# A matrix exponential taken from the head of a two-layer kernel and spread over the first row maxima of its attention

### Which function is being tuned?

```python
xn = layernorm(x)
# attention: 16 heads of 16 columns
q, k, v = split(xn @ c_attn_w + c_attn_b)
weights = softmax(causal(q @ k.T / 4))          # the kernel takes each row's maximum first
# mixture of experts
z = layernorm(xn) * ln_g + ln_b
abel = gelu(z @ abel_w + abel_b)
logits = z @ gate_w_moe + gate_b_moe            # top 2 of 8 experts
rot = expm(gens[0]) @ expm(gens[1]) @ expm(gens[2])     # three 256 x 256 generators
nonabel = moe(z) @ rot
g = sigmoid(concat(abel, nonabel) @ mix_w + mix_b)
y = xn + abel * (1 - g) + nonabel * g
```

### What was edited?

Stages 1 and 2 become one, so there are five. x and its normalized rows are held in two halves, one for each batch; the first chunks need the first half alone. The second half's statistics are computed between the first chunks, and the first normalization of a chunk moves from DVE to ACT. The second norm's variance is worked out from the first one's instead of from new statistics. The generators' norms come in chunk 1, their scaling in chunk 2, the series' terms 10, 9 and 8 around the routing, and the rest of the series, the transposes and two squarings are placed between the units of the first maxima. The remaining squarings and the product follow the maxima. The zeros written to `expert_in` move from stage 1 to the attention's head, and group 0's columns of q and k are loaded after chunk 3 instead of after the routing. The loads of the experts' first weights, whose SBUF lies over that of the generators, wait for the product.

```diff
+SPLIT = 8
+TWICE = 2
 # sync: loads and stores
-            n = NT // 4
-            for c in range(4):
-                sp.dma_start(X[:, c * n:(c + 1) * n, :], x_t[:, c * n:(c + 1) * n, :]).then_inc(s_x, 16)
-            sp.dma_start(ga[:, :, :, :], gens.rearrange("g (k p) n -> p g k n", p=P)).then_inc(s_g, 16)
-            sp.dma_start(gt[:, :, :, :], gens_t.rearrange("g (k p) n -> p g k n", p=P)).then_inc(s_g, 16)
+            sp.dma_start(X0[:, :, :], x_t[:, 0:NT // 2, :]).then_inc(s_x[0], 16)
...
-            sp.wait_ge(s_zero, 2)
-            for c in range(NBLK // 8):
-                sp.dma_start(rows(xs_d)[:, c * 8:(c + 1) * 8, :], zero[:, :].rearrange("p (t n) -> p t n", n=D)).then_inc(s_zd, 16)
-            stage_end(sp, 1)
+            sp.dma_start(ga[:, :, :, :], gens.rearrange("g (k p) n -> p g k n", p=P)).then_inc(s_g, 16)
+            sp.dma_start(gt[:, :, :, :], gens_t.rearrange("g (k p) n -> p g k n", p=P)).then_inc(s_g, 16)
+            sp.dma_start(X1[:, :, :], x_t[:, NT // 2:, :]).then_inc(s_x[1], 16)
...
+            for b in range(B):
+                with sp.Fori(0, CPB) as c:
...
+                if b == 0:
+                    sp.wait_ge(s_xrd, 16 * CPB)
+                    sp.wait_ge(s_qd, 64 * (CPB + 1))
+                    load_group(0, 0)
...
+            load_group(1, 1)
             load_v(0)
-            load_group(0, 0)
-            load_group(1, 1)
...
+            sp.wait_ge(s_zero, 2)
+            for c in range(NBLK // 8):
+                sp.dma_start(rows(xs_d)[:, c * 8:(c + 1) * 8, :], zero[:, :, :].broadcast_to([P, 8, D])).then_inc(s_zd, 16)
+            for qc in range(CPB):
+                store_max(0, 0, qc)
+            sp.wait_ge(s_rw, KD + 2)
             for e in range(E):
                 sp.dma_start(W1[:, e, :, :], w1[e, :, :].rearrange("(k p) f -> p k f", p=P)).then_inc(s_ew, 16)
-            for qc in range(CPB):
-                store_max(0, 0, qc)
 # scalar, in the chunks
+            first_norm(0)
             second_norm(0)
             for n in range(NC):
...
                 if n + 1 < NC:
+                    first_norm(n + 1)
                     second_norm(n + 1)
-                if n:
-                    abel_gate(n - 1)
...
                 act.activation(ABc[:, :, :], ps[:, 0:4, 0:D], ACT.Gelu).then_inc(s_ac, 1)
+                if n:
+                    abel_gate(n - 1)
+                if n in (1, 2):
+                    deviation(1, n - 1)
+                if n == 0:
+                    act.wait_ge(s_g, 32)
+                    act.activation(gb[:, :, :, :], ga[:, :, :, :], ACT.Abs).then_inc(s_nrm, 1)
+                if n == 2:
+                    act.wait_ge(s_nrm, 3)
+                    act.activation(gb[:, :, :, :], gt[:, :, :, :], ACT.Copy, scale=nrm[:, 1:2]).then_inc(s_scaled, 1)
+                    act.activation(er[:, :, :, :], ga[:, :, :, :], ACT.Copy, scale=nrm[:, 1:2]).then_inc(s_scaled, 1)
 # vector, in the chunks
+            moments(0)
+            first_scale(0)
+            second_scale(0)
...
+                if n == 1:
+                    norm_scale()
...
+            for n in range(NC):
+                evict(n)
+                if n < 3:
+                    (moments, first_scale, second_scale)[n](1)
 # vector, after the first maxima
             ring(0, None, 0, FIRST_PLAN)
+            dve.wait_ge(s_fev, 2)
+            dv.link(dve.tensor_tensor(rwp, rot[:, :, :], mixw[:, 1:2, :].broadcast_to([P, KD, D]), ALU.mult))
+            dv.link(dve.tensor_reduce(rwc, rwp, AX.X, ALU.add))
+            for k in range(KD):
+                dve.tensor_scalar(rwd[:, k, :], idf[:, :], rwc[:, k:k + 1], None, ALU.mult).then_inc(s_rw, 1)
 # tensor, the pieces
+            def horner(k, g):
+
+                b = 4 + g
+                if k < TAYLOR:
+                    pe.wait_ge(s_hev, (TAYLOR - 1 - k) * NROT + g + 1)
+                for m in range(KD):
+                    mm(half(b, m), idb[:, :], kid[:, k - 1, m, :], True, False)
...
+                            last = mm(half(b, m), gb[:, g, j, m * P:(m + 1) * P], er[:, g, j, :], False, j == KD - 1)
+                last.then_inc(s_hor, 1)
...
+            def square(i, g):
+
+                b = 4 + 2 * (g % 2)
+                pe.wait_ge(s_sqe, i * (2 * NROT) + (6, 4, 8)[g])
+                for m in range(KD):
+                    for j in range(KD):
+                        mm(half(b, m), et[:, g, j, m * P:(m + 1) * P], er[:, g, j, :], j == 0, j == KD - 1)
+                for m in range(KD):
+                    for j in range(KD):
+                        last = mm(half(b + 1, m), er[:, g, j, m * P:(m + 1) * P], et[:, g, j, :], j == 0, j == KD - 1)
+                last.then_inc(s_sqp, 1)
...
 # tensor, after the chunks
+            for k in (TAYLOR, TAYLOR - 1):
+                for g in range(NROT):
+                    horner(k, g)
...
-            mm(ps[:, 6, 0:NT * E], tri[:, :], both)
-            mm(ps[:, 7, 0:NT * E], ones_s[:, :], both).then_inc(s_cnt, 1)
-            stage_end(pe, 2)
+            mm(ps[:, 0, 0:NT * E], tri[:, :], both)
+            mm(ps[:, 1, 0:NT * E], ones_s[:, :], both).then_inc(s_cnt, 1)
+            for k in range(TAYLOR - 2, SPLIT - 1, -1):
+                for g in range(NROT):
+                    horner(k, g)
+            stage_end(pe, 1)
 # tensor, the first maxima
+                r, done = 0, 0
+                for step, u in enumerate(plan):
+                    while done < len(between) and done * (len(plan) - 4) < (step - 1) * len(between):
+                        work, args = between[done]
+                        work(*args)
+                        done += 1
...
+            series = [(horner, (k, g)) for k in range(SPLIT - 1, 0, -1) for g in range(NROT)]
+            series += [(mirror, (g,)) for g in range(NROT)] + [(first_square, (0,)), (square, (0, 1)), (square, (0, 2))]
+            series += [(square, (i, g)) for i in range(1, TWICE) for g in range(NROT)]
+            attention(None, 0, 0, FIRST_PLAN, 1, 192, series)
+            squares()
+            rotation()
+            pe.wait_ge(s_stack, 2)
```

More of the change, by code:

```diff
@@ L280, in build @@
         nri = sb("nri", [P, 8], I32, at=m1)
+        X1 = sb("X1", [P, NT // 2, D], at=m1)
+        XN1 = sb("XN1", [P, NT // 2, D], at=m1)
+        XN0 = sb("XN0", [P, NT // 2, D], at=m1)
+        X0 = sb("X0", [P, NT // 2, D], at=m1)
+        st = sb("st", [P, NT, 6], at=m1)
+        sm = sb("sm", [P, 12, NT], at=m1)
         wqkv = sb("wqkv", [P, KD, 3 * D], at=m1)
@@ L331, in build @@
         mn = sb("mn", [P, CPB, HG * TPC], at=m2)
+        sb("gap", [P, 56], at=m2)
+        qk0 = sb("qk0", [P, 2, HG, S], BF16, at=m2)
+        qk1 = sb("qk1", [P, 2, HG, S], BF16, at=m2)
+        vg = sb("vg", [P, 2, QT, HG, 32], at=m2)
+        vl = sb("vl", [P, QT, GR], at=m2)
+        Pt = sb("Pt", [P, PRING, CH], at=m2)
         n3 = sb("n3", [HG * TPC, CPB, 3, P], BF16, at=m2)
         nr = sb("nr", [HG * TPC, P], at=m2)
+        zero = sb("zero", [P, 1, D], at=m2)
+        qs, ks = [[t[:, w, :, :] for t in (qk0, qk1)] for w in range(2)]
         m2.close()
@@ L409, in build @@
         c_dve, c_act, c_pool, s_const = sem("c_dve"), sem("c_act"), sem("c_pool"), sem("s_const")
-        s_x, s_w, s_g = sem("s_x"), sem("s_w"), sem("s_g")
+        s_x, s_w, s_g = [sem(f"s_x{i}") for i in range(2)], sem("s_w"), sem("s_g")
         s_nrm, s_scaled = sem("s_nrm"), sem("s_scaled")
@@ new lines, in _, with load_stack @@
+            sp.dma_start(ga[:, :, :, :], gens.rearrange("g (k p) n -> p g k n", p=P)).then_inc(s_g, 16)
+            sp.dma_start(gt[:, :, :, :], gens_t.rearrange("g (k p) n -> p g k n", p=P)).then_inc(s_g, 16)
+            sp.dma_start(X1[:, :, :], x_t[:, NT // 2:, :]).then_inc(s_x[1], 16)
+            def load_stack(g, par, w, part):
+                half = slice(part * (S // 2), (part + 1) * (S // 2))
+                for c in range(len(QPART)):
+                    src = qk_d[(QPART, KPART)[w][c], w, ds(g * GR, GR), half].rearrange("(h d) t -> d h t", h=HG)
+                    sp.dma_start((qs, ks)[w][par][c * HS:(c + 1) * HS, :, half], src).then_inc(s_qk[par][part], 16)
@@ new lines, in load_rest, with load_group @@
+            def load_rest(g, par):
+                load_stack(g, par, 1, 0)
+                load_stack(g, par, 0, 1)
+                load_stack(g, par, 1, 1)
+            def load_group(g, par):
+                load_stack(g, par, 0, 0)
+                load_rest(g, par)
+            for b in range(B):
+                with sp.Fori(0, CPB) as c:
+                    n = c + b * CPB
+                    sp.wait_ge(s_x2h, n + 1)
+                    sp.dma_start(rows(x2_d)[:, ds(n * TPC, TPC), :], x2h[:, :, :]).then_inc(s_x2d, 16)
+                    for m in range(4):
+                        sp.wait_ge(s_q3, n * 4 + (m + 1 + 1))
+                        dst = qk_d[:, m // 2, :, :].rearrange("a r t -> r a t")[
```

(225 more changed lines are left out.)

162 lines of the change are left out of this document (66 added, 96 removed).

### What does the profiler show before the change?

One profiled execution on the slowest core, in us unless ns is written; L12 is line 12 of the kernel. 1 busy time (PEld: TensorE's weight loads), 2 busy tenths in 40 slices (PEclk: granted clock), 3 DMA queues, 4 the chain that ended last, 5 costly groups with the idle time before them and its releaser, 6 DMA issues.

```text
span 3270.1 us, 45199 instructions
## 1 busy us (share of the span) xinstructions
PE 2865.6 (88%) x14018; PEld 1320.2 (40%) x14055; DVE 2167.0 (66%) x3006; ACT 1420.8 (43%) x2463; POOL 1267.8 (39%) x1424
## 2 busy tenths in 40 slices
PE   6895798988988989869999999678899899999986
PEld 5662133333332333236666666563222233223222
DVE  3577876866866767022222222564999999999997
ACT  2341055655655656812122211435445445545442
POOL 1143012112212212210000000744888888898885
PEclk9997588988999989979999999888899999998978
DMA  6166413133132220041111111740000000000000
GB/s 206 52 213 161 152 28 61 28 59 55 34 58 38 51 48 24 19 135 32 32 30 32 32 31 26 224 152 7 1 14 20 1 20 20 1 20 14 1 13 20
DMA packets 175061, 176.60 MB, mean 54 GB/s; under 512 B 50674, under 2 KB 151541, under 8 KB 174749
## 3 DMA queue, kind: packets, MB, share of 16 engines
q1 hardware_dynamic: 168732, 157.52, 18.9%
q0 software_dynamic: 6144, 16.82, 1.6%
HBM read 100.46 MB, written 73.83 MB: 53 GB/s over the span
## 4 chain that ended last, share of the span: by engine, by line
PE 54%; DVE 18%; POOL 10%; issue 9%; ACT 4%; DMA 3%; SPq 1%; POOLq 0%; DVEq 0%; ACTq 0%; PEldq 0%
PE ps L1679 50%; DVE hh L1645 6%; DVE mp L1421 6%; POOL Ch L907 5%; DVE ps L1632 2%; PE ps L1887 2%; POOL yg L806 2%; DMA ks<-qk_parts 1%; ACT Pt L1029 1%; DVE tl L1622 1%; DVE q L1333 1%; SPq L529 1%; PE ps L1843 1%; SPq L620 1%; ACT dA L1209 1%
## 5 line engine op out<-in xcount | busy, mean ns | idle before, releaser
L1421 DVE TENSOR_REDUCE mp<-ps 128x1 f32<-128x1024 f32 (+7 forms) x768 | 669.4, 909 | 245.3 <-PE ps L1679 234.2
L1029 ACT ACTIVATE Pt<-ps 128x512 f32<-128x512 f32 (+3 forms) x1280 | 609.2, 539 | 477.3 <-PE ps L1679 472.2
L907 POOL TENSOR_TENSOR Ch<-hh,Cb 128x1024 f32<-128x1024 f32 x256 | 603.1, 2358 | 41.0 <-DVE hh L1645 41.0
L1679 PE MATMUL ps<-ks,qs 96*128 96x512 bf16 (+3 forms) x1280 | 392.0, 379 | 96.2 <-DVE mp L1421 48.6
L1645 DVE TENSOR_TENSOR_SCAN hh<-dA,hst,ps 128x512 f32<-128x512 f32 x384 | 472.8, 1262 | 0.0
L767 POOL TENSOR_SCALAR_AFFINE_SELECT Pt<-Pt 128x128 f32<-128x128 f32 x512 | 146.8, 292 | 837.1 <-ACT Pt L1029 828.6
L1679 PE MATMUL ps<-qs,ks 99*128 99x512 bf16 (+3 forms) x1280 | 406.9, 365 | 16.0 <-ACT Pt L1029 15.6
L1209 ACT ACTIVATE dA<-ps 128x1024 f32<-128x1024 f32 x256 | 261.8, 1023 | 356.2 <-PE ps L1679 355.8
L1679 PE MATMUL ps<-dtx,pick 32*128 32x512 f32 x1024 | 324.8, 685 | 74.0 <-DVE hh L1645 73.1
L1632 DVE TENSOR_TENSOR ps<-ps,Bb 128x512 f32<-128x512 f32 x512 | 325.4, 680 | 28.0 <-PE ps L1679 27.7
L1679 PE MATMUL ps<-dt,WA 32*128 32x512 f32 x1024 | 321.1, 706 | 15.6 <-ACT dA L1209 14.6
(11 more groups left out here) (303 smaller groups left out, 3770.5 us busy)
## 6 DMA issues: line engine op xcount, KB each, us to landing
W<-in_L_ffn_w SPq DMA_DIRECT2D x16, 1024.0 KB, 12.1
qk_parts<-q SPq DMA_DIRECT2D x32, 384.0 KB, 2.9
qs<-qk_parts SPq DMA_DIRECT2D x96, 128.0 KB, 6.1
ks<-qk_parts SPq DMA_DIRECT2D x96, 128.0 KB, 7.8
expert_out<-yb SPq DMA_DIRECT2D x72, 128.5 KB, 2.6
expert_in<-zero SPq DMA_DIRECT2D x9, 1024.0 KB, 11.5
xg<-expert_in SPq DMA_DIRECT2D x72, 128.0 KB, 2.7
X<-in_L_attn_x SPq DMA_DIRECT2D x4, 1024.0 KB, 9.7
```

What stands on the lines that cost most here:

```text
L907: pool.tensor_tensor(Ch[:, k % 6, :, :], hh[:, k % HRING, :, :], Cb[:, par:par + 1, :].broadcast_to([P, 2, CH]), ALU.mult).then_inc(s_Ch, 1)
L1029: act.activation(Pt[:, n % PRING, q0:CH], ps[:, 4 + n % SRING, q0:CH], ACT.Exp, scale=SCALE).then_inc(s_exp, 1)
L1421: dve.tensor_reduce(mp[:, qc, h, t % TPC, k0 // 1024:k0 // 1024 + 1], slot[:, 0:n], AX.X, ALU.max).then_inc(s_free, 1)
L1679: return pe.matmul(o, lhsT, rhs, start=start, stop=stop, **kw)
```

### How fast was the old version?

| | before |
|---|---|
| median of 3 runs | 3272.32 us (3270.14 to 3275.8) |
| the profiled execution | 3271.81 us, span 3270.1 us |
| PE busy | 2865.6 us (88%) |
| DVE busy | 2167.0 us (66%) |
| ACT busy | 1420.8 us (43%) |
| POOL busy | 1267.8 us (39%) |
| chain that ended last, by engine | PE 54%, DVE 18%, POOL 10%, issue 9%, ACT 4%, DMA 3% |

### Did it help?

New time over old: 0.9856, so faster.

The kernel after the change takes 3223.27 us (median of 4 runs, 3222.85 to 3230.02) against 3271.23 us before on the same chip: 0.9856 of the time, 95% interval 0.9844 to 0.9868, about 48 us less. The profiled execution has a span of 3222.0 us against 3270.1 us.

A forecast was written before the change was run, and what follows sets the result against it. TensorE's fp32 matrix-exponential chain was taken to bound the front, before a PE, DVE and ACT chain of chunks. Terms -120 - 11 + 22 + 18 + 20 = -71 us gave 3201 us; predicted 3203 us, range 3177 to 3238.

The forecast's parts named there:

- the head: Front before the chunks: exponential's removal leaves only half of x, its statistics and weights awaited; x2h about 30 us, -120 us.
- the row at 149.45 us: Time of x2h in the kernel before, which the forecast took as the first chunk's and the end of the front.
- Mis-sized term 1, the chunks: In the chunks: second half's statistics, norms and scale on DVE, plus 24 load issues holding up chunk four's stores; +22 us.
- The load ahead of the maxima: Loads issued at 300.48 us keep PE waiting until 312.72 us; moved under the chunks they give back about 11 us.
- the routing hides the series' first three terms: Between chunks and maxima: the first three series terms are hidden by the routing.
- Mis-sized term 2, the maxima: First maxima with series, transposes, six squarings: about 125 us for 107, +18; last squaring and rotation alone after them, +20 us.
- The idea: In the first maxima: at full clock PE needs some 47 us instead of 89.00, and about 110 with the series.
- What follows the maxima: After the first maxima the last squaring and the rotation stand alone, about 20 us.
- The way to the other side: PE stays at clock 0.52 through maxima, series, rotation: 220 us for 107, 40 us tail, near 3315 us; slower chance 0.03.

### Why was the prediction right in direction and range, and short by 23 us in its sum?

The forecast was 3203 us, in a range of 3177 to 3238; the time is 3223.27 us. The forecast said that the matrix exponential holds up the head, that about 120 us go there, and that part of it comes back in the chunks and in the first maxima. Its sum was -71 us; the measured change is -48 us.

**The main cause** is the head: the first chunk's normalized rows come at 19.79 us instead of 134.75 us, and 115 us are won there (120 forecast). That the two figures are so near is in part luck. The forecast took the row at 149.45 us for the first chunk's, which is the second chunk's, and put the first chunk's rows at 30 us after the change; both ends were too late, by 15 and 10 us. What it did not see is that two chains bound the head, one under the other. With the series, the transposes and the squarings left out of the kernel before, though they take 91 us there, the time fell by only 42 us (3273.67 to 3231.56): DVE's row statistics, which began at 30.37 us behind the exponential's norms and went through all 32 tiles of rows twice, come next. With the exponential put back in the head of the changed kernel and the new statistics kept, the first chunk's rows came at 139.9 us and the kernel took 3293.93 us, worse than before. Neither part alone gives what the two give: only with half the rows to wait for, no second count, and the exponential elsewhere does the first chunk start at 20 us. No run shows what the zeros' move out of the head does alone.

**Mis-sized term 1, the chunks: 22 us forecast, 36.7 measured.** The forecast counted here the second half's statistics and the 24 issues that load group 0's columns of q and k after chunk 3, which hold up the stores of the next chunk. With that load put back behind the chunks the long step fell from 36.5 to 17.9 us and the chunks as a whole from 177.0 to 160.5 us, so the load costs 16.5 us there: the queue stands still for its waits, then issues for 12.26 us, and the store behind it lands after 13.3 us. The other 20 us are more than the forecast left for them. In the trace stand 16 statistics (5.32 us) and their arithmetic on DVE between the first two chunks, and the generators' scaling on ACT between the third and the fourth. What the forecast left out is the first normalization, moved to ACT: it takes ACT 2.06 us in every chunk, it stands in the chain of waits, and with the load put back the four chunks behind all statistics and scaling step by 17.9 to 19.8 us where 17.1 was usual and 18.3 the last. No run takes these 20 us apart further.

**The load ahead of the maxima: 11 us forecast, 13.3 with the routing measured.** Right as a term, but it buys nothing: with the load put back the kernel took 3226.32 us against 3223.27 us, which the intervals do not separate. What the earlier load saves before and in the maxima it costs in the chunks. That the routing hides the series' first three terms was right: the way from the chunks to the maxima took 24.3 us with them and 25.2 us with the whole exponential in the head.

**Mis-sized term 2, the maxima: 18 + 20 us forecast, 47.6 measured** (130 us for 106.5, then 24). The idea was right: at full clock the maxima take in PE work far below its own time. Without the last seven terms, transposes and squarings the maxima took 108 us at a granted clock of 0.50, PE busy for 76 of them; with that work, by itself some 63 us, among them PE was busy for 106 of 130 us at 0.97. So PE's own products there became about 33 us shorter, an estimate from these numbers; the 512-column products of the scores went from 620 to 394 ns on average. By the traces that work and the squaring behind the maxima cost 35 us, the product and the gate's column the rest. With the series, transposes and first two squarings behind the maxima instead, the kernel took 3267.58 us, 44.3 us more, and nearly the whole gain was gone. So the maxima were a cheap place mainly because PE's own products there ran at half clock without that work. The maxima's 130 us were forecast as 125: DVE's 87 us and PE's 106 us overlap only in part. What follows the maxima took 24 us, not 20.

**The way to the other side**, which the forecast named, was that the clock of about 0.5 would be kept through maxima and series. It did not come about: the clock was 0.97 in the maxima. With 14.7 us of idleness at 0.50 put ahead of them, by loading the columns after the chunks, it was still 0.93, and maxima and what follows them took 158.9 us against 154.1.

### What carries over to other kernels?

Before work is taken off a chain at the head, take it out altogether and time that: the difference is what the next chain beneath leaves, here 42 of 91 us, and both have to be shortened for the full gain. A stretch in which two engines take turns and PE runs at half clock can take in foreign PE work at a fraction of its own time, if its pieces are placed between the units and not behind them: here some 63 us of work lengthened the maxima by 22 us. Look at what stands behind loads that are moved forward in a DMA queue: here the store behind them landed after 13.3 us in place of 5.0, and because its tile has one buffer, the whole loop stood still.

### What was not expected of the hardware?

The same maxima ran at a granted clock of 0.50 (1.2 GHz) over 108 us with PE busy for 76 us in two kernels that keep the series out from among them, one without it and one with it behind, and at 0.97 (nearly all the time 2.4 GHz) with the series among them. The Trainium skill, page "TensorE: Matmul & The Clock Gate", section "Part 1: The HAM clock gate", says "the default state is throttled, and activity releases the throttle"; these stretches agree. What the clock's return is worth here is seen by comparison: some 63 us of PE work at full clock, estimated from the fp32 records of 0.226 us (66 us when it ran behind the maxima), lengthened the maxima by 22 us only.
